# P times V issued for four or five chunks of keys at once, with six probability buffers

## What was changed

P times V is issued three times a quad, after its fourth, eighth and thirteenth chunk, so 12 times a batch in place of 26, for four, four and five chunks. The probabilities have six buffers, numbered on through the batches. Side units that stood on steps that now have P times V move one step on; all other odd steps keep theirs, and 14 even steps have neither. For batch 0, all of K and V is formed ahead of the first search, the second half of K in a tile of its own, and Q is loaded ahead of the text and audio of batch 1. To find room, the residual is read into `result`, after the store of the batch before; the mask shares `result`; `audio_t` has two buffers instead of three.

```diff
-PROBS = 4
-WHOLE = 3
+PROBS = 6
+WHOLE = 2
 SIDES = {
-    ... 9: "XT5 QP0", 11: "QP1 ", 13: "XT6 K0",
-    15: "K1", 17: "O0 K2", 19: "K3", 21: "F0-", 23: "F1-",
+    ... 9: "XT5 QP0", 11: "QP1 ", 14: "XT6 K0",
+    15: "K1", 18: "O0 K2", 19: "K3", 22: "F0-", 23: "F1-",
     25: "V0 V1", 27: "V2 V3", 29: "O1 V4", 31: "V5 V6", 33: "V7", 35: "V8", 37: "V9",
-    39: "K4", 41: "K5", 43: "O2 K6", 45: "K7", 47: "V10", 49: "V11", 51: "V12",
+    40: "K4", 41: "K5", 44: "O2 K6", 45: "K7", 48: "V10", 49: "V11", 51: "V12",
 }
-FIRST_STEP = {"QT": 0, "QP": 0, "V": 20}
+FIRST_STEP = {"QT": 0, "QP": 0, "K": 20, "V": 20}
+MIX_GROUPS = (4, 4, 5)
 MIXES = {}
-for k in range(STEPS):
-    straddles = k % 2 == 1 and k % SC == 0
-    MIXES.setdefault((k - k % 2 + (4 if straddles else 2)) % STEPS, []).append(k)
-MIXED_COPY = {2 * -(-SC * (q + 1) // 2) % STEPS: q for q in range(QUADS)}
+for q in range(QUADS):
+    for at, size in enumerate(MIX_GROUPS):
+        end = SC * q + sum(MIX_GROUPS[:at + 1])
+        MIXES[end % STEPS] = list(range(end - size, end))
+MIXED_COPY = {SC * (q + 1) % STEPS + 1: q for q in range(QUADS)}
...
+            return k_first if n == 0 and half == 1 else k_parts
...
-                                          probs[:, k % PROBS, T * at:T * (at + 1)],
+                                          probs[:, (STEPS * b + k) % PROBS, T * at:T * (at + 1)],
...
+                if b == -1:
+                    load_q(0)
                 if exists(b + 2):
                     load_text(sp, b + 2)
                     load_audio(sp, b + 2)
-                if exists(b + 1):
+                if exists(b + 1) and b >= 0:
                     load_q(b + 1)
...
-                    wait(sp, taken["F"], PER["F"] * b)
-                    sp.dma_start(residual[:, :, :], x[b].rearrange("(c p) d -> p c d", p=P))\
+                    wait(sp, stored, DMA * b)
+                    if b == 0:
+                        sp.wait_ge(mask_f_ready, 1)
+                    sp.dma_start(result[:, :, :], x[b].rearrange("(c p) d -> p c d", p=P))\
```

More of the change, by code:

```diff
@@ L208, in xattn_kernel @@
         tanh_gate = sb("tanh_gate", [P, 1])
-        mask_u8 = sb("mask_u8", [B, S], U8)
         setup_rows = v_rows[0:B, 1].rearrange("p c h d -> p (c h d)")
@@ L212, in xattn_kernel @@
         bias = setup_rows[:, SPAD:2 * SPAD]
+        k_first = v_rows[:, 1].rearrange("p c h d -> p (c h d)")[:, 0:PARTS * S_EVEN]\
+            .rearrange("p (a s) -> p a s", a=PARTS).bitcast(F32R)
         mask_t = sb("mask_t", [P, SC, B])
@@ L228, in xattn_kernel @@
         attn_t = sb("attn_t", [P, DC * TC, P])
-        residual = sb("residual", [P, TC, D])
         result = sb("result", [P, TC, D])
+        mask_u8 = result[0:B].rearrange("p c d -> p (c d)").bitcast(U8)[:, 0:S]
         full = {k: sem(f"full_{k}") for k in [*PER, "W", "MT"]}
@@ L333, in row_tiles, with parts_of_k @@
             return (1 - found_first[0], found_first[0])
+        def parts_of_k(n, half):
+            return k_first if n == 0 and half == 1 else k_parts
         def audio_places(index):
@@ L433, in load_k @@
                         sp.dma_start(k_rows[first:first + HD, 2 * q + j // 2, 0:S].bitcast(F32),
-                                     k_parts[frm:frm + HD, part, 0:S].bitcast(F32))\
+                                     parts_of_k(n, q // 2)[frm:frm + HD, part, 0:S].bitcast(F32))\
                           .then_inc(quad_in[q], DMA)
@@ L748, in take @@
                     if n == 0:
[L749 to L752, removed]
+                        if index == PIECES:
+                            act.wait_ge(bias_stored, DMA)
+                        nc.scalar.activation(parts_of_k(n, half)[:, 0, lo:hi], side[:, 0:hi - lo], ACT.Copy)\
                             .then_inc(k_high, 1)
@@ L762, in take @@
                     if index == 0 and n == 1:
-                        act.wait_ge(bias_stored, DMA)
+                        for q in (2, 3):
+                            act.wait_ge(quad_in[q], DMA * QUAD_DMAS)
                     if index == 0:
@@ L781, in body @@
                             act.wait_ge(scores_full, HALVES * b + at + 1)
-                            nc.scalar.activation(probs[:, k % PROBS, 2 * T * half:2 * T * (half + 1)],
+                            nc.scalar.activation(probs[:, (STEPS * b + k) % PROBS, 2 * T * half:2 * T * (half + 1)],
                                                  scores[:, at % SCORE_BANKS, :], ACT.Exp)\
@@ L850, in take @@
                     lo, hi = CUTS[piece], CUTS[piece + 1]
-                    nc.vector.tensor_tensor(k_parts[:, 1, lo:hi], side[:, 0:hi - lo],
-                                            k_parts[:, 0, lo:hi].bitcast(F32), ALU.subtract)\
+                    parts = parts_of_k(n, half)
+                    nc.vector.tensor_tensor(parts[:, 1, lo:hi], side[:, 0:hi - lo],
+                                            parts[:, 0, lo:hi].bitcast(F32), ALU.subtract)\
                         .then_inc(k_low, 1)
@@ L882, in take @@
                         dve.wait_ge(gate_ready, 1)
-                    wait(dve, stored, DMA * n)
                     nc.vector.scalar_tensor_tensor(
-                        result[:, index, :], side[:, 0:D], tanh_gate[:, 0:1], residual[:, index, :], ALU.mult, ALU.add)\
+                        result[:, index, :], side[:, 0:D], tanh_gate[:, 0:1], result[:, index, :], ALU.mult, ALU.add)\
                         .then_inc(taken["F"], 1)
@@ L969, in body @@
                     if k in MIXED_COPY:
-                        of, q = b - (k == 0), MIXED_COPY[k]
+                        of, q = b - (k == 1), MIXED_COPY[k]
                         if exists(of):
@@ L1017, in mask_columns @@
                 if n == 1:
-                    pool.wait_ge(bias_stored, DMA)
+                    for q in (2, 3):
+                        pool.wait_ge(quad_in[q], DMA * QUAD_DMAS)
                 wait(pool, mixed_done, STEPS * (n - 1))
@@ L1028, in split_k @@
                 if piece == 0:
-                    for q in (2 * (1 - half), 2 * (1 - half) + 1):
+                    for q in (range(2) if n == 1 and half == 0 else (2 * (1 - half), 2 * (1 - half) + 1)):
                         pool.wait_ge(quad_in[q], DMA * QUAD_DMAS * (n + half))
```

## The computation

```python
# x: (8, 256, 256), ctx: (8, 1601, 256), 16 heads of 16, all float32
a = layer_norm(ctx, ln_gamma, ln_beta)
Q = heads(x @ Wq.T); K = heads(a @ Wk.T); V = heads(a @ Wv.T)
scores = einsum('bhtd,bhsd->bhts', Q, K) * 0.25
attn = softmax(where(mask, scores, -inf), axis=-1)
out = einsum('bhts,bhsd->bhtd', attn, V) @ Wo.T
return x + tanh(gate) * out
```

## Baseline

| what | value |
|---|---|
| median of 3 runs | 855.59 us (854.99 to 861.38) |
| the profiled execution | 862.08 us, span 860.3 us |
| TensorE matmul busy | 817.8 us, 95% |
| VectorE busy | 636.8 us, 74% |
| ScalarE busy | 589.0 us, 68% |
| 100 to 700 us: TensorE, VectorE, ScalarE busy | 99 to 100%, 80 to 81%, 75 to 77%, granted clock 1.00 |
| TensorE idle ahead of the first search (52.24 us) | 7.20 us |
| VectorE idle ahead of each of the second four pieces of K (63 to 79 us) | 2.18 or 2.19 us |
| first scores | 86.5 us |

### Its profile

How to read it: one execution, slowest core, us unless ns; L and a number is a source line. 1 busy time by engine, 2 the same in 40 slices (tenths; PEclk the granted TensorE clock), 3 DMA queues, 4 the chain that set the end, 5 groups by cost and what they waited for, 6 DMA issues and landing times.

```text
span 860.3 us, 19953 instructions
## 1 busy us (share of the span) xinstructions
PE 817.8 (95%) x7517; PEld 544.9 (63%) x7517; DVE 636.8 (74%) x1571; ACT 589.0 (68%) x1109; POOL 344.0 (40%) x344
## 2 busy tenths in 40 slices
PE   5868999999999999999999999999999999999987
PEld 4735666666666666666666667666666666665543
DVE  6746679777887788777887788777977777787600
ACT  4510777788677877787677867787777867776652
POOL 6436430775139530774148431863058420200000
PEclk9865899999999999999999999999999999999965
DMA  4770767056651758065742667075633646070000
GB/s 141 162 105 4 118 151 115 19 75 150 98 95 17 118 139 142 5 89 147 112 71 36 98 150 134 2 113 144 116 45 52 110 52 116 8 115 2 27 1 13
DMA packets 49887, 73.30 MB, mean 85 GB/s; under 512 B 13160, under 2 KB 43384, under 8 KB 49792
## 3 DMA queue, kind: packets, MB, share of 16 engines
q1 hardware_dynamic: 49104, 72.03, 46.4%
q10 hardware_dynamic: 688, 0.00, 0.0%
HBM read 25.78 MB, written 6.87 MB: 38 GB/s over the span
## 4 chain that ended last, share of the span: by engine, by line
PE 88%; DVE 7%; ACT 2%; issue 2%; DMA 1%; POOL 0%; SPq 0%; DVEq 0%; ACTq 0%
PE found L636 24%; PE mixed L654 23%; PE sides L354 18%; PE scores L615 12%; DVE piece_max L813 4%; PE sides L561 3%; PE sides L580 2%; PE sides L597 2%; PE sides L585 1%; PE scores L354 1%; ACT probs L782 1%; DMA text<-in_x 1%; PE sides L592 1%; DVE bn L892 1%; PE sides L573 1%
## 5 line engine op out<-in xcount | busy, mean ns | idle before, releaser
L813 DVE TENSOR_REDUCE piece_max<-found 128x1 f32<-128x400 f32 (+2 forms) x1024 | 540.9, 565 | 138.9 <-PE found L636 135.3
L782 ACT ACTIVATE probs<-scores 128x512 f32<-128x512 f32 x832 | 452.2, 596 | 167.8 <-PE scores L615 165.3
L636 PE MATMUL found<-k_rows,q_rows 51*128 51x400 f32 (+1 forms) x1024 | 339.3, 401 | 14.5 <-issue 7.2
L615 PE MATMUL scores<-q_rows,k_rows 51*128 51x256 f32 x1664 | 304.2, 315 | 8.1 <-ACT probs L782 8.1
L636 PEld LDWEIGHTS found<-k_rows,q_rows 51*128 51x128 f32 x1024 | 191.6, 190 | 155.9 <-DVE piece_max L813 99.1
L654 PE MATMUL mixed<-probs,v_rows 128*17 128x256 f32 x3328 | 228.2, 393 | 0.2 <-ACT probs L782 0.2
L615 PEld LDWEIGHTS scores<-q_rows,k_rows 51*128 51x128 f32 x1664 | 209.3, 189 | 20.5 <-ACT probs L782 14.7
L654 PEld LDWEIGHTS mixed<-probs,v_rows 128*17 128x17 f32 x3328 | 77.4, 98 | 79.7 <-issue 22.3
L364 POOL TENSOR_SCALAR audio<-audio,mean_var,rstd 128x256 f32<-128x256 f32 x91 | 110.1, 1221 | 24.2 <-DVE rstd L917 21.7
L1012 POOL TENSOR_TENSOR rstd<-var_eps,minus_half 128x13 f32<-128x13 f32 x8 | 19.6, 2456 | 172.7 <-DVE var_eps L901 172.7
L1047 POOL CAST audio_hi<-audio_t 128x512 fp32r<-128x512 f32 (+1 forms) x49 | 27.7, 566 | 96.7 <-ACT audio_t L732 96.7
(11 more groups left out here) (102 smaller groups left out, 672.1 us busy)
## 6 DMA issues: line engine op xcount, KB each, us to landing
k_rows<-k_parts SPq DMA_DIRECT2D x384, 100.1 KB
audio<-in_ctx SPq DMA_DIRECT2D x24, 512.0 KB, 5.3
q_rows<-q_scratch SPq DMA_DIRECT2D x48, 128.0 KB, 4.1
q_scratch<-q_parts SPq DMA_DIRECT2D x8, 512.0 KB, 7.2
text<-in_x SPq DMA_DIRECT2D x8, 256.0 KB, 2.6
residual<-in_x SPq DMA_DIRECT2D x8, 256.0 KB, 4.0
out_dram<-result SPq DMA_DIRECT2D x8, 256.0 KB, 2.6
k_rows<-bias_scratch SPq DMA_DIRECT2D x64, 13.0 KB
```

The costliest lines, as they stand in the source:

```text
L615: mm = nc.tensor.matmul(scores[:, at % SCORE_BANKS, T * j:T * (j + 1)], k_rows[first:first + ALL_ROWS, 2 * q + j, P * c:P * (c + 1)], q_ro ...
L636: nc.tensor.matmul(found[:, at % FOUND_BANKS, 0:hi - lo], q_rows[first:first + ALL_ROWS, b % 2, pair, P * c:P * (c + 1)], k_rows[first:fir ...
L782: nc.scalar.activation(probs[:, k % PROBS, 2 * T * half:2 * T * (half + 1)], scores[:, at % SCORE_BANKS, :], ACT.Exp)\
L813: nc.vector.tensor_reduce(piece_max[:, q % 2, TC * (2 * (j % 2) + j // 2) + c, piece:piece + 1], found[:, at % FOUND_BANKS, 0:width], AX.X ...
```

## Forecast, written ahead of the run

TensorE was taken to bound the kernel through the seven batches that prepare another. Added waits of 74 us, less 22 for fewer bursts and 9 in the first pass, made it 43 us slower: 899 us, range 866 to 935.

## On the chip

Run time went up by 9.7%.

The kernel after the change took 942.87 us (median of four runs, 937.67 to 946.78) against 856.91 us before (median of four runs as well): a ratio of 1.0967, 95% interval 1.0918 to 1.1016. The profiled execution took 946.78 us, with a span of 945.0 us.

A forecast was written before the change was run, and what follows sets the result against it.

The forecast's parts named there:

- 74 less seven eighths of 22: First seven batches: 74 us lost to added waits; fewer bursts return about 22 us over all eight batches.
- a gain of 3: Last batch: its share of the 22 us from fewer bursts over eight batches, its waits taken to change little.
- A step of scores with nothing behind it makes the next one wait for probabilities, and long bursts don't return it.: 14 steps a batch, seven batches: 0.75 us lost each (2.35 against 1.60 us), 74 us in all.
- A burst less saves 0.20 us.: P times V on TensorE: 0.20 us saved a burst, fourteen fewer a batch over eight batches, about 22 us back.
- The second tenth: Ahead of each P times V burst: a switch estimated to cost as much again as the burst's own 0.10 us.
- The sum holds waits at the full clock only.: All batches: waits were priced at granted clock 1.00; further waits lowering TensorE's clock were named without a size.
- The last batch, waiting already, changes little.: Last batch, without side units: TensorE already waits on probabilities there, so no added wait was counted.
- The first pass gains about 9 us.: First pass: VectorE spared four idle times of 2.2 us, K's products fit TensorE's 7.20 us of waiting; about 9 us.
- The forecast's way to the other side: Score banks and the searching engines' slack hide the waits, leaving only savings, about 826 us; faster by over 1%: chance 0.12.
- A rival of ours, that long bursts cost of themselves: Follow-up rival on long bursts, on TensorE or by its clock: batches above 102 us, whole above 890; no chance given.
- nothing behind a step: Follow-up theory: only steps without work behind them cost, 0.94 us each; spreading side units gives about 870 us.

## Review

### Why the prediction had the direction right and the size wrong

The forecast was 899 us, 43 us slower, within 866 to 935; the kernel became 86 us slower, 942.87 us. The main cause of the loss is the new schedule: 14 times a batch, two steps of scores follow each other with neither P times V nor side units between them (a doubled step), and TensorE waits for ScalarE to empty one of the two score banks. With the first pass and the buffers of the change but the old schedule, the kernel took 848.23 us, against 860.71 us for the kernel before beside it; so the schedule costs about 95 us, and the rest of the change gains about 12.

In the traces the span grew by 85 us. The seven batches that prepare another lost 66.5 us at the pace of the full clock, where 55 were forecast (74 less seven eighths of 22). Another 14 us there came in batches with stretches of a lower clock, which had no term. The last batch lost 15.5 us, where the sum had a gain of 3. The first pass gained 10.9 us, where 9 were forecast.

1. **A step of scores with nothing behind it makes the next one wait for probabilities, and long bursts don't return it.** The mechanism was right, the size too small. It was put at 0.75 us, two steps of three searches (1.60 us) against 2.35 us for a pair in the last batch of the kernel before. That pair had five searches, and so did 72 of the 84 doubled steps in the second to the seventh batch after the change, with a median of 2.35 us. Single steps before took 0.62 us with two searches and 0.80 with three (medians), so the pair would take 1.42 and 0.93 us are lost. With the pairs of four searches, which lost more, the 14 pairs of a batch took 33.3 us in place of 19.5: 13.8 us lost, not 10.5. About 2.5 us came back, since in the kernel before, steps behind short side units had waited too. That ScalarE sets most of it was shown by cutting its instructions: with VectorE's searches reduced over a quarter of their columns the pair took 2.26 us, and with ScalarE's probabilities also cut to a quarter 1.71. The 0.3 us that are left above 1.42 are not explained by a run.

2. **A burst less saves 0.20 us.** It saved about 0.12 us. Two chunks took 0.99 us and four 1.85 (medians), so two chunks cost 0.86 and what is left of the first is 0.13. The second tenth, estimated for a switch ahead of the burst, is shown by no run. Fourteen bursts fewer gave 1.75 us a batch back, not 2.8: in the two batches at the full clock P times V took 23.94 us, before 25.69. The Trainium skill, "TensorEngine Tiling (Array Packing)", section Key Properties, says that a change of tiling mode drains the engine. The 0.13 us that a burst takes beyond its chunks agree with that, though no run tells a drain from other costs of a burst.

3. **The sum holds waits at the full clock only.** This step failed in kind. Lower clocks were named as a risk but had no term. Two of the first seven batches ran wholly at the full 2.4 GHz, in 104.9 us each against 95.4 before, which makes the 66.5 us over seven. The others had stretches at 1.2 GHz (granted clock 0.50) and took 106.3 to 109.5 us: another 13.7 us in all. With the old schedule put back, the granted clock was 1.00 from 95 to 743 us. TensorE, ahead of such a stretch and in it:
```profile
399.91:402.76 2.85, 1.98 (x15) 1.43 (x14) 2.41 (x6) 2.69 (x6) 2.09 (x3) 1.00 1.01 157
403.20:406.40 3.20, 3.20 (x26) 1.88 (x29) 1.70 (x5) 1.82 (x4) 1.09 (x1) 0.50 0.62 88
```
The first row is a doubled step, with TensorE busy for 1.98 of 2.85 us at the full clock; behind it the clock is at half while TensorE is busy throughout. The two batches at the full clock had 14 doubled steps each as well (33.4 us), so such a step doesn't by itself settle when the clock falls. The Trainium skill, "TensorE: Matmul & The Clock Gate", section "A second HAM failure mode: psum-queue depth-cycling", tells of short idle times between groups of matmuls, from cycling through PSUM banks, that make the clock fall and rise again. The trace agrees: the longest wait for a score bank is 0.9 us, and between 90 and 823 us the granted clock fell to 0.50 and rose again eight times.

4. **"The last batch, waiting already, changes little."** This was wrong: it took 117.7 in place of 102.2 us. Its waits were known, but they now stand in runs of three to five steps, and the long bursts follow them at half the clock. In the chain that ended last, two bursts of the same 40 instructions:
```profile
850.19 3.97 PE mixed L665 x40
...
878.45 2.28 PE mixed L665 x40
```
and the granted clock (before the DMA share) in each:
```profile
850.19:853.50 3.31, 3.31 (x36) 1.45 (x40) 0.50 (x2) 0.70 (x2) 0.00 (x0) 0.51 0.02 5
878.45:880.70 2.25, 2.25 (x42) 1.04 (x42) 0.50 (x2) 0.69 (x2) 0.00 (x0) 1.00 0.46 117
```
By the granted clock of the whole batch, 0.73 against 0.81, some 25 us more were spent at half of it, which an estimate puts at up to 12 of the 15.5 us. By the starts of TensorE's instructions, P times V in the last batch took 43.0 us in place of 35.0, though in the batches at the full clock all its bursts took 23.9, and scores and searches took 64.3 in place of 56.3. So about half of the loss is the clock in the bursts; how the other half divides between waits and clock isn't settled. Short bursts in the last batch alone, tried in a kernel with its side units spread one to a step, made that kernel 13.3 us faster (900.37 against 913.66). In its trace the last batch took 108.0 us against 113.3, not the 102 of before.

5. **The first pass gains about 9 us.** Right: the first scores came 10.9 us sooner. VectorE began its searches at the same time (52.94 us, before 52.95). Behind that, its four idle times of 2.2 us were gone, and so were the four subtractions of 0.57 us for K that had stood there: 11 us.

The forecast's way to the other side, banks that hide the waits, didn't occur. A rival of ours, that long bursts cost of themselves, fell for the batches that prepare another: P times V took 24.8 us a batch in place of 25.7. But a plain reading of "nothing behind a step" fell too. With the 38 side units spread one to a step, so that 12 of the 14 doubled steps were gone, the kernel still took 913.66 us. In its timeline a unit of 0.6 us didn't cover the 1.1 to 1.9 us that ScalarE needed for a step's probabilities and the unit before, and the next step took 1.24 us in place of 0.80. P times V, in pieces of 1 us behind every second step, was work that hid ScalarE; gathering it left too little for the steps between.

### What to carry to other kernels

Work that looks like overhead on the bound engine, such as a short burst, may be what hides another engine. Before gathering it, count for each step between the bursts how long the bound engine works until it needs the next buffer, and how long the other engine takes to free one; a mean load of 75% says nothing of that. Price a wait twice on TensorE: by its own length, and by the clock that it may take from the work behind it.

### What the runs showed of the hardware that was not expected

TensorE's busy time hides such waits. The same 939 matmul instructions of a batch, both at a granted clock of 1.00, were busy for 95.09 us before and 98.69 us after. A search counts as 0.34 to 0.45 us in the timelines; in a queue at the full clock the next matmul starts within 0.2 us, so most of that overlaps, and ahead of a wait it doesn't. That batch, with TensorE 94% busy (98.69 of 104.9 us), waits in 13 places, 0.9 us at most, 6.0 us in all.

The clock fell to half without any long pause. Between 86 and 823 us of the kernel after, TensorE's waits were these:
```profile
PE scores L626 <- ACT probs L793: 25.7, 50, 0.9
PE found L647 <- DVE piece_max L824: 16.2, 43, 0.7
```
None was longer than 0.9 us, and five of the first seven batches still had a granted clock under 1.00.
